# A convolution layer's first stage: four PSUM banks for its products, one token buffer, and a row group's normalisation within one step

**Profile.** How to read it: one execution, slowest core, us unless ns; L and a number is a source line. 1 busy time by engine, 2 the same in 40 slices (tenths; PEclk the granted TensorE clock), 3 DMA queues, 4 the chain that set the end, 5 groups by cost and what they waited for, 6 DMA issues and landing times.

```text
span 2696.1 us, 60548 instructions
## 1 busy us (share of the span) xinstructions
PE 2031.2 (75%) x20124; PEld 1896.3 (70%) x20125; DVE 1631.3 (61%) x4385; ACT 1274.0 (47%) x2717; POOL 1071.2 (40%) x1444
## 2 busy tenths in 40 slices
PE   5788799999688869787888755552699999994332
PEld 4677699998677768776777745452699999993221
DVE  3466465665556547555565545455587888885544
ACT  4566343333366635454544424331477777772111
POOL 3445322222254432434443431567455566662000
PEclk9999799999899979888887875555899999996555
DMA  4222355665422246555565566544566555455887
GB/s 132 80 82 60 103 167 140 164 172 159 116 86 77 59 118 200 166 162 176 179 205 179 166 195 241 178 173 150 167 201 203 160 155 152 148 157 192 279 285 248
DMA packets 334948, 433.66 MB, mean 161 GB/s; under 512 B 87469, under 2 KB 260141, under 8 KB 333805
## 3 DMA queue, kind: packets, MB, share of 16 engines
q1 hardware_dynamic: 260945, 294.85, 37.6%
q0 software_dynamic: 41024, 97.10, 10.4%
q10 hardware_dynamic: 32784, 39.07, 4.4%
HBM read 277.12 MB, written 159.94 MB: 162 GB/s over the span
## 4 chain that ended last, share of the span: by engine, by line
PE 43%; issue 14%; DMA 12%; DVE 11%; ACT 7%; another core or an unknown queue 5%; SPq 4%; DVEq 2%; POOL 2%; POOLq 0%; ACTq 0%
PE ps_y L418 15%; PE ps_o L992 6%; PE ps_a L418 5%; PE ps L418 5%; PE ps_b L929 4%; DMA o_acc<-res_scratch 3%; DMA o_y<-expert_out 3%; DMA expert_out<-e_out,dest 3%; POOL expert_out L2227 1%; DVE stats L1568 1%; DVE rows_st L1630 1%; PE ps_tok L831 1%; PE ps_a L875 1%; PE ps_o L979 1%
## 5 line engine op out<-in xcount | busy, mean ns | idle before, releaser
L418 PE MATMUL ps_y<-cat_hi,wp 128*128 128x288 f32 x2048 | 500.1, 319 | 9.2 <-issue 7.9
L2183 POOL DMA_DIRECT2D patches<-rows_scratch x352 | 196.8, 601 | 612.1 <-PE ps_o L979 392.5
L2227 POOL DMA_INDIRECT expert_out<-e_out,dest x304 | 317.5, 1044 | 237.0 <-issue 127.2
L418 PEld LDWEIGHTS ps_y<-cat_hi,wp 128*128 128x128 f32 x2048 | 366.7, 201 | 17.7 <-issue 16.5
L2141 POOL TENSOR_TENSOR taps<-taps,g_rows 96x108 f32<-96x108 f32 (+3 forms) x440 | 237.7, 567 | 271.3 <-ACT g_rows L1241 267.5
L418 PE MATMUL ps_y<-cat_lo,wp 128*128 128x288 f32 x1024 | 315.9, 309 | 15.9 <-issue 15.9
L1663 DVE SCALAR_TENSOR_TENSOR cat_lo<-ps_o,cat_hi 128x288 fp32r<-128x288 f32 (+1 forms) x576 | 227.2, 418 | 135.6 <-ACT cat_hi L1315 80.2
L1309 ACT ACTIVATE bands<-ps_b 112x288 f16<-112x288 f32 (+4 forms) x256 | 105.0, 410 | 418.8 <-PE ps_b L929 324.9
L1315 ACT ACTIVATE cat_hi<-ps_o 128x288 fp32r<-128x288 f32 (+1 forms) x576 | 212.9, 384 | 137.4 <-remote 70.5
L1655 DVE SCALAR_TENSOR_TENSOR bands<-ps_b,bands 112x288 f16<-112x288 f32 (+4 forms) x256 | 116.3, 454 | 264.2 <-ACT bands L1309 221.2
L992 PE MATMUL ps_o<-bands,patches 112*128 112x72 f16 (+2 forms) x4608 | 206.3, 202 | 49.8 <-issue 29.4
(11 more groups left out here) (241 smaller groups left out, 4855.3 us busy)
## 6 DMA issues: line engine op xcount, KB each, us to landing
e_x<-expert_in SPq DMA_DIRECT2D x152, 260.0 KB
o_y<-expert_out SPq DMA_DIRECT2D x48, 768.0 KB, 5.4
patches<-rows_scratch SPq DMA_DIRECT2D x160, 192.0 KB
patches<-rows_scratch SPq DMA_DIRECT2D x256, 108.0 KB
patches<-rows_scratch SPq DMA_DIRECT2D x192, 112.0 KB
x_in<-in_x SPq DMA_DIRECT2D x48, 384.0 KB, 3.3
rows_scratch<-rows_st SPq DMA_DIRECT2D x48, 384.0 KB, 3.0
y_scratch<-y_acc SPq DMA_DIRECT2D x48, 384.0 KB
```

The source lines that it names most:

```text
L418: mm = eng.matmul(out, lhs[p], rhs[q], start=start and n == 0, stop=stop and n == 2)
L2183: pool.dma_start(patch_target(s, n), patch_source(m, s, n)).then_inc(patch_pooled[s % RING], 16)
L2227: pool.indirect_dma_start(out=ys_dram, out_offset=bass.IndirectOffsetOnAxis(ap=at, axis=0), in_=e_out[:, u, j], in_offset=None).then_inc(e ...
```

**Starting point.**

| | us |
|---|---|
| median of 3 runs | 2691.06 |
| lowest, highest | 2680.68, 2694.08 |
| the profiled execution | 2697.92 |
| its span, first to last instruction | 2696.1 |
| PE busy | 2031.2 (75%) |
| PEld busy | 1896.3 (70%) |
| DVE busy | 1631.3 (61%) |
| ACT busy | 1274.0 (47%) |
| POOL busy | 1071.2 (40%) |

**Reference program.**

```
def _branch(x, w, d):
    f = conv(x, w, padding=d, dilation=d)          # 9 filter logits per pixel
    f = softmax(f, over the 9 taps)
    patches = the 9 pixels of a 3 x 3 window with dilation d
    return einsum('ngrkp,ngkp->ngrp', patches, f)  # weighted sum of the 9
...
outs = [x] + [_branch(x, w, d) for w, d in zip((w_a, w_b, w_c, w_d), (1, 4, 8, 12))]
y = conv1x1(concatenate(outs, axis=1), w_proj) + b_proj
y = relu(group_norm(y))
```

**Modification.** PSUM in the first stage is cut anew: `ps_tok` has one buffer (two banks), `ps_a` and `ps_ft` a ring of four banks. `wait_free` looks at unit n-4. Tokens of group k+1 are now made at the head of step k, after the normalisation of group k has read the one buffer; DVE takes their statistics at the head of its step, their factors after `xc_lo`; ACT does the four rows of the normalisation of k+1 in one piece, between the copies of tap 3 and of the second own product. Exponentials are taken for two batches at a time, in place (`f_pow` goes), after steps 10, 16 and 22; their weights follow one per step in the two steps after, their turned halves one step later. In the last group taps 2 and 3 come before the own products, and the turned halves of batches 4 and 5 and the weights of batch 5 come after the last step. The first set of patches of the second stage is loaded at the end of the first stage, as soon as the memory under it is free (`free_first_patches`).

The core of the diff:

```diff
@@ -319,12 +319,12 @@
 
 
         with ExitStack() as r1:
-            ps_tok = psum(r1, "ps_tok", [128, 2, R, C])
+            ps_tok = psum(r1, "ps_tok", [128, R, C])
             ps_ch = psum(r1, "ps_ch", [128, CC, 512])
             with ExitStack() as r2:
-                ps_a = psum(r2, "ps_a", [128, 2, 512])
+                ps_a = psum(r2, "ps_a", [128, BANKS, 512])
             with ExitStack() as r2:
-                ps_ft = psum(r2, "ps_ft", [128, 2, 1024], F16)
+                ps_ft = psum(r2, "ps_ft", [128, BANKS, 1024], F16)
         with ExitStack() as r1:
             ps_b = psum(r1, "ps_b", [128, 512])
             ps_k = psum(r1, "ps_k", [128, 512])
...
 
+        def weighed_in(k):
+
+            b = summed_in(k - 1)
+            if b is not None and b % 2 == 1:
+                return b - 1
+            b = summed_in(k - 2)
+            return b if b is not None and b % 2 == 1 else None
+
         def turned_in(k):
 
-            return (k - 8) // 3 if k >= 8 and (k - 8) % 3 == 0 else None
+            return weighed_in(k - 1)
 
...
@@ -468,7 +476,9 @@
                 if k_:
                     late_products(k_ - 1)
                 units += [("tap", m_, k_, 0), ("tap", m_, k_, 1)]
-            late_products(GROUPS - 1)
+            units += [("tap", m_, GROUPS - 1, 2), ("tap", m_, GROUPS - 1, 3)]
+            units += [("own", m_, GROUPS - 1, 0), ("turned", m_, BATCHES - 4, 0), ("own", m_, GROUPS - 1, 1), ("turned", m_, BATCHES - 4, 1)]
+            units += [("turned", m_, BATCHES - 3, 0), ("turned", m_, BATCHES - 3, 1)]
             units += [("logits", m_, BATCHES - 2), ("logits", m_, BATCHES - 1)]
             units += [("turned", m_, b_, h_) for b_ in (BATCHES - 2, BATCHES - 1) for h_ in range(2)]
...
 
-            if n >= 2:
-                if units[n - 2][0] == "logits":
-                    eng.wait_ge(f_taken, taken_through(n - 2))
+            if n >= BANKS:
+                if units[n - BANKS][0] == "logits":
+                    eng.wait_ge(f_taken, taken_through(n - BANKS))
                 else:
-                    eng.wait_ge(product_kept, kept_through(n - 2))
+                    eng.wait_ge(product_kept, kept_through(n - BANKS))
 
         def kind(s):
 
...
             return ring[0:KIN[b], n * 2 * C:(n + 1) * 2 * C]
+
+        def free_first_patches(eng, m):
+
+            eng.wait_ge(tok_ready, (m + 1) * GROUPS)
+            eng.wait_ge(ch_ready, (m + 1) * GROUPS)
+            eng.wait_ge(rows_done, (m + 1) * GROUPS)
+            for u in range(2):
+                eng.wait_ge(rows_stored[u], 16 * (m * (GROUPS // 2) + 2))
+            eng.wait_ge(pads_zeroed, 16 * 4 * IMAGES)
...
@@ -662,6 +681,10 @@
                         store_rows(k - 4)
                 for k in range(GROUPS - 4, GROUPS):
                     store_rows(k)
+                free_first_patches(sp, m)
+                for n in range(loads(0)):
+                    if not second_queue(0, n):
+                        sp.dma_start(patch_target(0, n), patch_source(m, 0, n)).then_inc(patch_loaded[0], 16)
                 for u in range(2):
...
+                    if s:
+                        load_patches(s)
                     behind = s - UNITS1 - 18
                     if behind >= 0 and behind % 2 == 0:
...
                     pe.wait_ge(x_loaded[u], 16 * (m * (GROUPS // 2) + k // 2 + 1))
+                    after(pe, xn_done, N + k)
                     for r in range(R):
                         for c in range(CC):
-                            mm = pe.transpose(ps_tok[0:W, u, r, c * 128:(c + 1) * 128],
+                            mm = pe.transpose(ps_tok[0:W, r, c * 128:(c + 1) * 128],
                                               x_in[:, u, c, r * W:(r + 1) * W], ident[:])
                     mm.then_inc(tok_ready, 1)
 
...
                     for c in range(CC):
-                        mm = three_passes(pe, ps_a[0:W, n % 2, 0:GCOL],
+                        mm = three_passes(pe, ps_a[0:W, n % BANKS, 0:GCOL],
                                           [z[:, k % 2, c, r * W:(r + 1) * W] for z in (xc_hi, xc_lo)],
...
@@ -897,22 +922,27 @@
                             turn_filters(turned_in(k + 1), o)
 
                 def step(k):
+                    if k + 1 < GROUPS:
+                        tokens(k + 1)
                     channels(k)
                     if k:
                         late_products(k - 1)
                     tap_products(k, 0)
-                    if k + 2 < GROUPS:
-                        tokens(k + 2)
                     tap_products(k, 1)
 
                 tokens(0)
-                tokens(1)
                 pe.wait_ge(w_lo_done, 1)
                 for k in range(GROUPS):
                     if k == 7:
                         pe.wait_ge(shift_loaded, m * 16 + 16)
                     step(k)
-                late_products(GROUPS - 1)
+                tap_products(GROUPS - 1, 2)
+                tap_products(GROUPS - 1, 3)
+                for o in range(CC):
+                    own_products(GROUPS - 1, o)
+                    turn_filters(BATCHES - 4, o)
+                for o in range(CC):
+                    turn_filters(BATCHES - 3, o)
                 logits(BATCHES - 2)
                 logits(BATCHES - 1)
...
 
-                def normalise(k, rows):
+                def normalise(k):
                     act.wait_ge(nmr_done, N + k + 1)
                     if k >= 2:
                         act.wait_ge(rows_done, N + k - 1)
-                    for r in rows:
-                        last = act.activation(xn[:, k % 2, r], ps_tok[0:W, k % 2, r], ACT.Identity,
+                    for r in range(R):
+                        last = act.activation(xn[:, k % 2, r], ps_tok[0:W, r], ACT.Identity,
                                               bias=nmr[0:W, k % 2, r:r + 1], scale=rstd[0:W, k % 2, r:r + 1])
-                    if R - 1 in rows:
-                        last.then_inc(xn_done, 1)
+                    last.then_inc(xn_done, 1)
 
...
                     act.wait_ge(f_sub, m * BATCHES + b + 1)
-                    after(act, f_dve, 3 * (m * BATCHES + b))
-                    act.activation(f_pow[:], f_low[:, b % 2], ACT.Exp).then_inc(f_exp, 1)
+                    act.activation(f_low[:, b % 2], f_low[:, b % 2], ACT.Exp).then_inc(f_exp, 1)
...
-                def late_products(k):
-                    more = k + 1 < GROUPS
-                    for o in range(CC):
-                        keep_products(k, 2 + o)
-                        keep_own(k, o)
-                        if more and turned_in(k + 1) is not None:
-                            keep_filters(turned_in(k + 1), o)
-
                 def step(k):
+                    turned = turned_in(k)
                     act.wait_ge(ch_ready, N + k + 1)
                     act.activation(xc_hi[:, k % 2], ps_ch[:, :, 0:T], ACT.Copy).then_inc(xc_hi_done, 1)
+                    if k:
+                        keep_products(k - 1, 2)
                     if k + 1 < GROUPS:
-                        normalise(k + 1, (0, 1))
+                        deviation(k + 1)
                     if k:
-                        late_products(k - 1)
+                        keep_own(k - 1, 0)
+                        if turned is not None:
+                            keep_filters(turned, 0)
+                        keep_products(k - 1, 3)
                     if k + 1 < GROUPS:
-                        normalise(k + 1, (2, 3))
+                        normalise(k + 1)
+                    if k:
+                        keep_own(k - 1, 1)
+                        if turned is not None:
+                            keep_filters(turned, 1)
                     keep_products(k, 0)
-                    if summed_in(k) is not None:
+                    keep_products(k, 1)
+                    if summed_in(k) is not None and summed_in(k) % 2 == 1:
+                        exponentials(summed_in(k) - 1)
                         exponentials(summed_in(k))
-                    if k + 2 < GROUPS:
-                        deviation(k + 2)
-                    keep_products(k, 1)
 
                 deviation(0)
-                deviation(1)
-                normalise(0, range(R))
+                normalise(0)
                 for k in range(GROUPS):
                     step(k)
-                late_products(GROUPS - 1)
+                keep_products(GROUPS - 1, 2)
+                keep_products(GROUPS - 1, 3)
+                for o in range(CC):
+                    keep_own(GROUPS - 1, o)
+                    keep_filters(BATCHES - 4, o)
+                for o in range(CC):
+                    keep_filters(BATCHES - 3, o)
                 exponentials(BATCHES - 2)
                 exponentials(BATCHES - 1)
...
 
                 def step(k):
                     u = k % 2
+                    if k + 1 < GROUPS:
+                        statistics(k + 1)
                     dve.wait_ge(xc_hi_done, N + k + 1)
```

(39 more changed lines are left out.)

3 lines of the change are left out of this document (1 added, 2 removed).

**Predicted.** It took the step to be bounded by the chain PE, bank, ACT, PE. Savings of 39.7 + 34.6 + 3.0 + 6 + 8.2 = 91.5 us gave 2600 us against the median 2691.1, range 2578 to 2640 (8 in 10).

**Effect.** The kernel now needs 3.5% less time.

The changed kernel takes 2595.97 us (median of 9 runs, 2583.2 to 2607.43) where the kernel before takes 2690.83 (10 runs on the same chip): a ratio of 0.9648, 95% interval 0.9626 to 0.9669, so 94.9 us less by the medians. The profiled execution took 2589.08 us, its span 2587.3. From it: busy time by stretch, first steps 1 to 22 of both images, then a normal step, a logits step, the step with the paired exponentials, a step with turned filters, a step with both the earlier trace rows; last the five us in the middle of the stop of image 0.

A forecast was written before the change was run, and what follows sets the result against it.

The forecast's parts named there:

- Four banks, bank waits at nothing: First stage: each bank waits for the unit four earlier, ACT is at most two behind, so bank waits cost nothing.
- The step is PE's own 7.2, with the loop 0.3 behind: Normal step, first stage: PE's work of 7.2 us sets it, normalisation loop ends at 6.9; taken as 7.3.
- Rival (a): First stage: the normalisation loop sets the step, 8.2 us if it grows by 1.2; 2640 us in all; chance 0.18.
- Sum per image: Steps 1 to 22, first stage: 182.1 us in image 1, 39.7 saved; 34.6 saved in image 0.
- Contention: First stage, POOL's adds running beside DVE's weights and rows: 1.0 us per six steps, bounds 0 and 3.8.
- The stop of image 0: First stage, image 0: DVE's wait for a row store behind a large constant remains, 13 us.
- Start: Start of the first stage: one set of tokens goes ahead instead of two, 1.5 us per image, 3.0 saved.
- First patches: Start of the second stage: patches loaded ahead spare PE's first branch waits, 4.1 us per image, 8.2 saved.
- rival (c): Second stage: the preload hides nothing, the second patches still late; 2608 us; chance within the forecast's 0.70.
- Tail: End of the first stage: earlier tap 3 lets POOL's last adds end sooner, 3 us per image, 6 saved.
- Rival (b): First stage: PE's stop in each step lowers the clock, steps of 14.4 us; 2756 with half of them; chance 0.04.
- Rival (d): First stage: copies merely move and taps wait as before, only 33 us won, 2658 us in all; chance 0.05.

The follow-up runs named there:

- weights4: The changed kernel with the weights of the odd batches two steps later (14 and 20 instead of 12 and 18): 2594.49 us, ratio 0.962 to the kernel before.
- banks2: The changed kernel with a ring of two banks instead of four: 2633.54 us, ratio 0.9858 to the kernel before.

**Why the prediction came out, step by step.**

- **Four banks, bank waits at nothing.** Right, and shown by the two-bank ring: 55 of the 95 us hang on the banks. Three are enough for a normal step; the steps with turned filters and behind the exponentials use the fourth.
- **The step is PE's own 7.2, with the loop 0.3 behind.** Right: 7.22, spare 0.36. The added copies used the spare up and lengthened the step by what was left over. Rival (a) was near, but nothing stretched the loop in a normal step.
- **Sum per image, mis-sized.** 182.1 predicted, 177.65 measured, and 10 us over both images, in the direction of the gain. The step at 7.3 instead of 7.21 is 2 of the 4.5 us per image. Contention (1.0 per six steps) and logits waiting for taps (0.75 each, six per image) were put at 6.5 together: the trace has that wait twice per image, 2.4 in all, and it is the contention, as `weights4` shows. I counted one cause under two names. The paired exponentials were put at 1.3 and cost 1.4 (10.10 against 8.72), in their own step by this count and not in the one behind; and the sum left them out behind step 22, whose 10.10 stands against my 9.65.
- **The stop of image 0.** 13 predicted, 19.09 - 7.22 = 11.9 measured (the `xc_hi` at 68.51 and 87.60). That the change leaves it was right; the reason, a store behind a constant on SP's queue, was not: on ACT's queue it stays.
- **Start.** 1.5 per image predicted. The first normalisation of image 1 does start 1.9 sooner, 10.59 behind the table load at 649.19 where it was 12.53 behind the one at 700.28:

```profile
700.28 1.28 ACT L1214 ACT_TABLE_LOAD   x1 [11.28 <-SPq L403]
649.19 1.28 ACT L1244 ACT_TABLE_LOAD   x1 [10.41 <-SPq L403]
659.78 1.92 ACT L1262 ACTIVATE xn<-ps_tok,nmr,rstd 96x256 f32<-96x256 f32 x4 [0.43 <-DVE nmr L1612]
```

  By the `xc_hi` of step 1 nothing of it is left: 673.29, 24.10 behind the load, against 724.33, 24.05 behind it. In image 0 that copy comes at 39.68 instead of 41.60, at 40.36 in the second profile. So 1.2 to 1.9 in all, not 3.0.
- **First patches.** 8.2 predicted, 6.3 measured: the second set of patches of image 1 is still 1.0 late, a part of rival (c), and 1.5 goes in image 1 at the lower clock.
- **Tail.** I gave the earlier tap 3 of the last group 3 us per image. POOL ends 13.7 behind the last `xc_hi` instead of 15.7, 2.0 per image, but the old order ends there too, so the reordering has no share in it. That the new order of the steps ahead brings the 2.0 is argued and not shown.
- **Rival (b), the clock.** In the stretch of image 1 the granted clock is 1.00, the higher of its two levels, with rings of two, three and four banks. The rule of the Trainium skill (TensorE: Matmul & The Clock Gate, A second HAM failure mode: psum-queue depth-cycling), by which cycling through banks lets the clock swing, would have cost time in `banks2` most of all, which has a stop in its normal steps (26 waits, 25.6 us in that stretch); its clock stayed at 1.00. **Rival (d)**, that copies merely move, gave 33 us; that is near what the change brings with two banks (38).

The sum came to 91.5 us; the medians differ by 94.9, and the profiled execution shows 101.3 up to the end of the two stages. In the main the mechanism was right, but that the sum came so close is partly luck: the stretches gave 84.4 us where 74.3 were predicted, and start, tail and patches 12 where it was 17. Some 5 of the 101.3 us belong to no term; they lie behind the last `xc_hi` of each image, and what brings them stays open.

**What to carry over.**

Before blaming an engine for late copies, count how many units of its producer pass between a bank's fill and its next use, and put that against the longest thing the copier does in between; here 1.9 us of normalisation against units of 0.9 and 1.0 needed one bank more than two. When a stage becomes bound by one engine, what is left are the events that stop that engine, one by one, and each has its own price: here a bulk constant (12 us once), a pair of table loads (1 to 1.4 us each) and DVE's work beside POOL's adds (0.8 to 1.2 us on POOL). Here a transfer that nobody waits for stopped the kernel through one that somebody does; another queue did not help, an earlier time did.

**What was not expected of the hardware.**

A row store of 384 KB that lands in some 4 us elsewhere in the stage took 22.8 and 24.4 us behind 846 KB and 396 KB of constants, from SP's queue or ACT's alike, while the DMA share of the changed kernel was 0.12. The same seven adds of POOL took 4.0 to 4.4 us alone and 5.25 beside DVE's weights. The Trainium skill (SBUF — State Buffer, Who interferes with whom) has a VectorE instruction with two SBUF inputs hold off a GpSimd instruction that reads SBUF; the 0.8 to 1.2 us that moved with the weights agree in direction.
